# Unread 128-column products on TensorE in front of the layer-norm transposes of a four-layer kernel

**Trace summary.** One profiled execution on the slowest core, in us unless ns is written; L12 is line 12 of the kernel. 1 busy time (PEld: TensorE's weight loads), 2 busy tenths in 40 slices (PEclk: granted clock), 3 DMA queues, 4 the chain that ended last, 5 costly groups with the idle time before them and its releaser, 6 DMA issues. The chain is left out here.

```text
span 4147.4 us, 66284 instructions
## 1 busy us (share of the span) xinstructions
PE 3717.0 (90%) x24448; PEld 2274.3 (55%) x24448; DVE 2623.6 (63%) x5691; ACT 2149.6 (52%) x4272; POOL 1650.5 (40%) x1849
## 2 busy tenths in 40 slices
PE   7988899898898889999988888998998889899898
PEld 4544575645554457464655445656465454565556
DVE  4765736766676573676667657467666765646766
ACT  5755743433675574343466657334347575733434
POOL 3554443222455445322245444422325544542232
PEclk9999999999998999999999999999999999999999
DMA  4032220202303222020320412211022032221102
GB/s 137 17 95 71 82 81 26 77 11 78 110 16 96 70 82 81 22 81 11 110 77 15 120 54 83 72 40 63 22 102 80 29 106 56 77 71 42 61 25 109
DMA packets 94528, 275.81 MB, mean 67 GB/s; under 512 B 25472, under 2 KB 25984, under 8 KB 73088
## 3 DMA queue, kind: packets, MB, share of 16 engines
q1 hardware_dynamic: 94208, 271.58, 20.4%
HBM read 201.24 MB, written 4.19 MB: 50 GB/s over the span
## 5 line engine op out<-in xcount | busy, mean ns | idle before, releaser
L813 POOL TENSOR_SCALAR probs<-probs,row_inv 128x512 f32<-128x512 f32 x1024 | 693.0, 692 | 643.6 <-DVE row_inv L728 643.5
L672 ACT ACTIVATE probs<-probs,row_max 128x512 f32<-128x512 f32 x1024 | 733.6, 726 | 129.4 <-DVE row_max L744 128.3
L567 PE MATMUL ps<-ident,probs 128*128 128x128 f32 x4096 | 608.9, 290 | 173.4 <-ACT pT L666 147.2
L567 PEld LDWEIGHTS ps<-ident,probs 128*128 128x128 f32 x4096 | 478.8, 147 | 383.7 <-ACT pT L666 210.7
L666 ACT ACTIVATE pT<-ps 128x512 f32<-128x512 f32 x768 | 430.5, 602 | 113.0 <-PE ps L567 112.3
L377 PE MATMUL ps<-mix,wring 128*128 128x512 f32 x1024 | 477.5, 603 | 5.0 <-DMA wring<-in_blocks_dram 3.4
L542 PE MATMUL ps<-kstack,qstack 96*128 96x512 f32 (+1 forms) x1024 | 380.2, 466 | 19.0 <-DVE row_max L744 10.4
L744 DVE CUSTOM_DVE_ANT_0 probs<-ps,maskA 128x512 f32<-128x512 f32 x512 | 329.3, 681 | 43.9 <-PE ps L542 43.9
L744 DVE CUSTOM_DVE_ANT_0 probs<-ps,neg 128x512 f32<-128x512 f32 x512 | 340.6, 685 | 8.8
L377 PEld LDWEIGHTS ps<-mix,wring 128*128 128x128 f32 x1024 | 193.9, 192 | 204.2 <-issue 184.8
L1543 POOL TENSOR_TENSOR hinv<-hvar,minus_half 128x32 f32<-128x32 f32 x24 | 146.2, 6093 | 378.8 <-DVE hvar L1263 378.8
(11 more groups left out here) (178 smaller groups left out, 7022.5 us busy)
## 6 DMA issues: line engine op xcount, KB each, us to landing
wring<-in_blocks_dram SPq DMA_DIRECT2D x151, 1024.0 KB, 5.2
qstack<-hi SPq DMA_DIRECT2D x256, 64.0 KB, 2.0
kstack<-hi SPq DMA_DIRECT2D x256, 64.0 KB, 2.0
maskA<-in_mask_dram SPq DMA_DIRECT2D x9, 1024.0 KB, 7.6
rows<-in_rows_dram SPq DMA_DIRECT2D x8, 1024.0 KB, 5.9
qstack<-hi SPq DMA_DIRECT2D x256, 32.0 KB, 2.0
qstack<-lo SPq DMA_DIRECT2D x128, 64.0 KB, 2.0
kstack<-lo SPq DMA_DIRECT2D x128, 64.0 KB, 2.0
```

The costliest lines, as they stand in the source:

```text
L567: ins = nc.tensor.transpose(tile[:, qc * P:(qc + 1) * P], probs[:, m % PSLOTS, qc, kc * P:(kc + 1) * P], ident[:, :])
L672: nc.scalar.activation(p, p, ACT.Exp, bias=row_max[:, n % PSLOTS, qc:qc + 1], scale=-1.0, accum_out=row_sum[:, n % PSLOTS, qc:qc + 1]).the ...
L813: nc.gpsimd.tensor_scalar(p, p, row_inv[:, (n - 1) % PSLOTS, qc:qc + 1], 1.0, ALU.mult, ALU.mult)\
```

**Old kernel.**

| what | value |
|---|---|
| time, median of 3 runs | 4139.7 us (4137.18 to 4140.56) |
| the profiled execution, its own time | 4149.18 us |
| its span | 4147.4 us |
| TensorE busy (matmul) | 3717.0 us, 90% |
| mean granted TensorE clock | 0.954 |
| VectorE, ScalarE, GpSimd busy | 63%, 52%, 40% |
| norm transposes, line 429, 448 listed | 105.9 us busy, mean 393 ns |
| TensorE idle just before them | 126.7 us, of it 126.2 until VectorE's normalised tile |

**Task.**

```python
def _layernorm(x, axis=-1, eps=1e-05):
    m = jnp.mean(x, axis=axis, keepdims=True)
    v = jnp.var(x, axis=axis, keepdims=True)
    return (x - m) / jnp.sqrt(v + eps)
...
            xa = _ln(x, ln1_w, ln1_b)
            sx = jnp.concatenate([state[:, 1:2] - xa[:, :1], xa[:, :-1] - xa[:, 1:]], axis=1)
            xxx = jnp.tanh((xa + sx * maa_x) @ maa_w1).reshape(b, l, 5, DM)
...
            xc = _ln(x1, ln2_w, ln2_b)
            sx2 = jnp.concatenate([state[:, 0:1] - xc[:, :1], xc[:, :-1] - xc[:, 1:]], axis=1)
            xk2 = xc + sx2 * ffn_maa_k
            xr2 = xc + sx2 * ffn_maa_r
            rr = jax.nn.sigmoid(xr2 @ Wfr.T)
            kk = jnp.square(jax.nn.relu(xk2 @ Wfk.T))
            return x1 + rr * (kk @ Wfv.T)
```

**Patch.** A helper `fill` issues n products of the identity with itself, into 128 columns of a bank which a later product of TensorE overwrites; none of them is read or signals anything. It is called in front of the four waits of the norm transposes (10, 11 or 21 products a norm, none for ln2), 22 more between further waits in front of ln1, in the first heads of two attentions (tags 0 and 2), ahead of the first mixer products, ahead of the `fk` products, and at the end of the last layer.

```diff
+        def fill(pe, tile, n, at_=0):
+            for _ in range(n):
+                nc.tensor.matmul(tile[:, at_ * P:(at_ + 1) * P], ident[:, :], ident[:, :], start=True, stop=True)
+
         def pe_turn(pe, tag, src, what, wait, matrix=None):
             for c in range(C):
                 tile = take(pe, what, tag, c)
                 for t in range(C):
-                    wait(pe, c, t)
+                    wait(pe, c, t, tile)
...
+        FILL = {'ln1': (2, 2, 3, 4), 'ln2': (0, 0, 0, 0), 'ln3': (0, 0, 7, 3)}
+        for l in (2, 3):
+            FILL |= {f'a{l}': (0, 0, 7, 3), f'f{l}': (6, 6, 6, 3)}
+
         def pe_norm_turn(pe, tag, src):
-            def wait(pe, c, t):
+            def wait(pe, c, t, tile):
                 if c == 0:
+                    if (tag, t) == ('ln1', 0):
+                        fill(pe, tile, 3)
+                        pe.wait_ge(*dve_done.when('moments', 'ln0', 3))
+                        fill(pe, tile, 5)
+                        pe.wait_ge(*pool_done.when('rstd', 'ln0', 3))
+                        fill(pe, tile, 4)
+                        pe.wait_ge(*pool_done.when('x0', 2))
+                        fill(pe, tile, 5)
+                        pe.wait_ge(*dve_done.when('moments', tag, 0))
+                        fill(pe, tile, 5)
+                        pe.wait_ge(*pool_done.when('rstd', tag, 0))
+                    fill(pe, tile, FILL[tag][t], t)
                     pe.wait_ge(*dve_done.when('xn', tag, t))
...
@@ in pe_attention, ahead of the scores of head n, key chunk loop
+                if t == 0 and n in (1, 2):
+                    fill(pe, ps[:, OBANK, :], 6 - 2 * n)
+                if t == 2 and n == 0:
+                    fill(pe, ps[:, OBANK, :], 5)
                 if n < A.heads and i == 0:
                     pe.wait_ge(sems[f'stack{g % 2}'], stack_total(A, g))
...
@@ in pe_rwkv
             for fc in range(C):
+                fill(pe, ps[:, 1, :], (3, 2, 3, 0)[fc])
                 mixer(0, fc)
...
             pe_norm_turn(pe, f'f{l}', xn2)
             parts_wait(pe, f'fk_{l}')
+            fill(pe, ps[:, 0, :], 7)
             for fc in range(C):
                 pe.wait_ge(*dve_done.when('xk2_lo', l, fc))
...
             pe.wait_ge(*act_emptied.when('fr', l, C - 1))
+            if l == 3:
+                fill(pe, ps[:, RING0, :], 5)
```

**Predicted.** TensorE was taken to bound most of the kernel, but to wait for VectorE around layer norms. Terms 2.0 + 4.0 + 2.1 gave 8.1 us a sample, 32 over four, taken as about 26: 4114 us, range 4097 to 4132.

**Outcome.** New time over old: 0.9968, so close to no change.

| | before | after |
|---|---|---|
| time, median | 4136.43 us (22 runs, 4120.35 to 4145.61) | 4125.27 us (22 runs, 4105.35 to 4133.24) |
| ratio after to before | | 0.9968, 95% interval 0.9958 to 0.9979 |
| the traced execution, own time | 4149.18 us | 4120.6 us |
| its span | 4147.4 us | 4118.8 us |
| mean granted TensorE clock | 0.954 | 0.986 |

The change made the kernel faster by about 13 us (0.32%, interval 9 to 17). The two traced executions differ by 28 us, more than the medians do: the traced one of the kernel before took longer than each of the 22 timed ones (4120.35 to 4145.61), so the difference between these two traces is no measure of the change.

A forecast was written before the change was run, and what follows sets the result against it.

The forecast's parts named there:

- The clock: Around the layer norms: idle TensorE drops to the lower clock, 0.54 before ln1's first transpose; fill products should hold it up.
- ln1, 2.0 us a sample: At ln1's transposes and the 32 projection products behind them: 1.3 and 1.0 us lost, about 2.0 saved a sample.
- What a fill costs: In the idle places ahead of norm transposes: about 0.13 us each, 24 taking 3.1 of 8.5 us, off the path.
- the fills would leave ln1's idle place two thirds empty: At ln1's wait: the clock may still fall in part of the places, so about 26 us instead of 32.
- The feed-forward norms, 2.0 us each, 16 in all: At a sample's two feed-forward norms: 1.3 us lost in transposes, 1.7 in about nine products; 2.0 saved at each.
- ln3 and the attention norms, 0.7 each, 8.4 in all: Behind ln3 and two attention norms ScalarE and VectorE pace; of some 2.5 us clock loss only 0.7 each is real.
- The way named to the other side: Clock falls despite fills, each costs 0.27 us, transposes start about 0.5 us late at some twenty places: 4150 us.

**Why the prediction was right in its range and wrong in its terms.**

The forecast was 4114 us, 26 us less than before, within 4097 to 4132; the median is 4125.27, 13 us less by the ratio. The direction and the range held. The sum did not come about as it was written: it came to 32 us, was cut to 26 by judgment, and of its terms only the first was of the right size.

**The clock (right).** The forecast said that a low clock costs time behind the norms and that the new products would hold it up. The time at the lower clock fell from 387 to 117 us, thirteen ln1 transposes from 3.03 to 1.86 us.

**ln1, 2.0 us a sample (right).** The stretch from ln1 to the first values of the next attention takes 153.2 us over the four samples in all five traces of kernels that have the ln1 products, alone or with others, and 160.9 to 161.7 us in the six traces without them, so about 8.1 less or 2.0 a sample. TensorE sets the pace there: 32 projection products stand directly behind the transposes, and they take 13.97 us in place of 14.97.

**What a fill costs (wrong, without effect).** It was put at 0.13 us, the time of a transpose, which is one record of the trace; a fill product is two records and takes 0.25. Six take 1.50 us in an idle place of 1.5 to 1.7, and TensorE still waits 0.3 us behind them. The forecast also took off 6 us because the fills would leave ln1's idle place two thirds empty; they fill 4.25 of 5 us of it.

**The feed-forward norms, 2.0 us each, 16 in all (wrong; this is the term that failed).** The stages behind them are shorter by 1.6 and 2.5 us over the four samples, 4.1 in place of 16 (3.3 between the two kernels that both have 64 products in front). The forecast priced TensorE's own time, 1.3 us of transposes and 1.7 us of products (nine products at the 0.22 us that its own rows give are 2.0), took 2.0 of the 3.0 as saved, and did not look at who paces the stage. It is VectorE. TensorE there, the thirteen transposes of the norm and the first feed-forward products, kernel before and then kernel after:

```profile
786.66 2.94 PE L429 MATMUL ps<-ident,xn 128*128 128x128 f32 x13 [0.78 <-DVE xn L400]
791.60 0.70 PE L1075 MATMUL ps<-act_hi,ffn_w 128*128 128x512 f32 x2 [2.00 <-ACT act_hi L1388]
```

```profile
786.37 1.86 PE L434 MATMUL ps<-ident,xn 128*128 128x128 f32 x13 [0.26 <-DVE xn L400]
...
791.07 0.73 PE L1102 MATMUL ps<-act_hi,ffn_w 128*128 128x512 f32 x2 [1.28 <-DVE act_lo L1322]
```

The transposes end 1.4 us earlier, the next products start 0.5 us earlier, and ahead of them TensorE waits for ScalarE or VectorE in both. VectorE's timeline, kernel before and then kernel after:

```profile
787.99 0.69 DVE L1099 TENSOR_TENSOR sx<-xa 128x512 f32<-128x512 f32 x1 [1.38 <-ACT xa L442]
...
790.77 0.68 DVE L1293 TENSOR_TENSOR act_lo<-mix,act_hi 128x512 fp32r<-128x512 f32 x1
...
814.32 0.69 DVE L1293 TENSOR_TENSOR act_lo<-mix,act_hi 128x512 fp32r<-128x512 f32 x1 [0.83 <-ACT act_hi L1388]
```

```profile
787.55 0.69 DVE L1128 TENSOR_TENSOR sx<-xa 128x512 f32<-128x512 f32 x1 [1.24 <-ACT xa L463]
...
790.34 0.68 DVE L1322 TENSOR_TENSOR act_lo<-mix,act_hi 128x512 fp32r<-128x512 f32 x1
...
813.88 0.69 DVE L1322 TENSOR_TENSOR act_lo<-mix,act_hi 128x512 fp32r<-128x512 f32 x1 [0.82 <-ACT act_hi L1417]
```

VectorE's chain stands 0.44 us earlier at its first instruction (0.28 of it is an offset that the two traces have before the norm) and is 0.44 earlier at its last, 26 us later. TensorE ran faster between and then waited again. In the waits of the kernel after (total us, times, longest) the one for VectorE's low parts ahead of the MLP's first products (first line) was 0.5 us before, and that ahead of the feed-forward block's `fr` products (second line) is new:

```profile
PE ps L357 <- DVE lo L1718: 7.4, 16, 0.9
...
PE ps L366 <- DVE act_lo L1322: 4.3, 16, 0.3
```

With the feed-forward norms' products alone the two stages also gained 1.6 and 2.5 us, and the whole time did not measurably move (4129.91 against 4130.46 us).

**ln3 and the attention norms, 0.7 each, 8.4 in all (too high).** ln3 gave 0.4 to 0.6 us in all four samples together, the eight attention norms 1.3 to 1.8 us together up to the mixing.

**The main cause of the measured outcome.** The clock stays up at the norms, but only behind ln1 is TensorE the engine that the next stage waits for. The stages behind ln1, ln3 and the feed-forward norms are shorter by 12.8, 13.0 and 11.8 us over the four samples in three pairs of traces (two of the kernels as they are, one with 64 useless products in front of both), and 8.1 to 8.5 of that is ln1. With the attention norms that makes about 14 us where the forecast had 32, and the 22 timed executions show 13 (9 to 17). This is a sum over stages that repeat, not a proof that the whole time is made up so, for something else moves the time by as much.

**What no term counted: shifted instructions.** Between its attention norm and its feed-forward norm each RWKV layer has rows of 128 tiny products on TensorE; such a stretch is called a body here. In the midst of a row TensorE stands still for 0.5 to 3.0 us and goes on 1.2 to 1.6 us after the next 16 KB block of instructions has landed, and the clock can drop right after (to 0.54 behind one of 2.38 us). In 88 bodies of eleven traces a body took 174.1 us in the mean with no such stand (12 bodies), 177.3 with one (44), 180.6 with two (28) and 184.7 with three (4): some 3.5 us each. Where they fall hangs on how many instructions stand ahead: with 64 useless products in front of the whole program, one whole block of 256 instructions, seven of the nine stands of the kernel before came at the same product, with 32, half a block, none did. The kernel before was 12 us slower with the 32, beyond their own duration, and 18 us slower than with the 64. The change adds 1208 matmul records of fill with as many loads (206 instruction packets in place of 196), and so deals the stands anew.

Shifts also move stages without such rows, as the clock falls or holds behind the same idle time: with the 64 products in front, all of the kernel before that lies outside the bodies and behind its first norm was 7.5 us shorter. In two pairs of traces the changed kernel is 24 to 26 us shorter there, but 11 to 13 of that can't be put down to the change: they lie in the attentions behind ln1 and ln2 and in the first heads of the next sample, and between the two kernels that both have 64 products in front they are gone, and the whole difference there is 9.4 us. That 24 to 26 is near the forecast's 26 is chance.

**What stays open.** Whether the new places of the stands helped or hurt the changed kernel: its bodies were 1.9 us shorter, 11.1 us longer and 3.8 us shorter in the three pairs of traces, and the other timed executions were not traced. So it may be partly luck, of unknown size, that the measured 13 us lie so near the 14 of the stages. The kernel with the ln1 products alone is 8 us shorter in its stage and not measurably faster as a whole (4131.77 against 4130.46 us). The kernel with only the products in the attention heads and at the end is 18 us slower (4148.84 us), more than its one trace explains.

**The way named to the other side** (the clock falls all the same, fills no longer fit) did not happen: the clock is 1.00 through the norm stretches looked at. Its price was too low by the same factor of two as the fill's: six fills at half the clock would take about 3 us (an estimate, twice the 1.50 measured).

**What to carry to other kernels.**

Clock that is bought back is worth something only where TensorE sets the pace: read who ends the next wait before pricing a faster matmul. Here it was 2.0 us a sample where TensorE sets the pace, and 0.1 to 0.8 us a stage where it is another engine. In a kernel with long rows of tiny products every added TensorE instruction can move the places where TensorE stands, and here a mere shift moved the time by 12 to 18 us. So for a change of a few tenths of a per cent trust only the stages that repeat, take two traces of each kernel, and put a control beside both kernels that only shifts the instructions, by half a block and by a whole one: two traces without the control would have credited this change with 24 to 26 us.

**What the runs showed of the hardware.**

- TensorE stood still for 0.5 to 3.0 us in the midst of rows of tiny products, "issue" in the profile, and went on 1.2 to 1.6 us behind a landed packet of 16384 bytes on the instruction queue.
- The place repeats to the single product between executions (six of nine and eight of nine stands) and under a shift of 256 instructions (seven of nine), and not at all under one of 128 (none of nine).
- Behind the same idle time of 2.58 us the granted clock was 0.63 in one trace and 1.00 in another of the same products (eight took 5.37 and 3.67 us).
- Isolated 32-row products at the very start of the program took 0.43 us each (13.82 us for 32), where rows of the same form later in the kernel take 1.84 us for 123 records.
- Outside the bodies the same kernel repeats closely in two traces (2504.6 and 2505.6 us, 2480.5 and 2479.4 us), but not when its instructions are shifted (2498.9 and 2497.1 us for the kernel before, 2487.7 for the kernel after); single timed executions of either kernel spread over 25 to 28 us.
